# A GRU with a mixture of experts on one core: the input projection dealt out over other steps, and the copy of x in sixteen pieces

**Profiler page.** How to read it: one execution, slowest core, us unless ns; L and a number is a source line. 1 busy time by engine, 2 the same in 40 slices (tenths; PEclk the granted TensorE clock), 3 DMA queues, 4 the chain that set the end, 5 groups by cost and what they waited for, 6 DMA issues and landing times.

```text
span 1506.6 us, 88673 instructions
## 1 busy us (share of the span) xinstructions
PE 1407.2 (93%) x37792; PEld 1228.1 (82%) x37792; DVE 1039.6 (69%) x4102; ACT 899.9 (60%) x2321; POOL 414.3 (27%) x850
## 2 busy tenths in 40 slices
PE   1887878899999999999999999999999999998997
PEld 1887777888888888988888888888888888885664
DVE  6787778877767777677777777767777777764333
ACT  6776666555555555555566555655556655554664
POOL 1010112123322322223332223222333222326343
PEclk9898888899999999999999999999999999999999
DMA  8345512112212222112222122211222212223431
GB/s 293 99 150 150 155 62 49 32 25 46 42 38 45 46 46 39 36 43 45 40 46 39 39 47 46 40 37 41 46 39 46 39 39 47 39 39 79 60 48 16
DMA packets 98915, 88.64 MB, mean 59 GB/s; under 512 B 41311, under 2 KB 74079, under 8 KB 98528
## 3 DMA queue, kind: packets, MB, share of 16 engines
q0 software_dynamic: 17952, 33.64, 12.8%
q1 hardware_dynamic: 77408, 47.75, 11.2%
q10 hardware_dynamic: 3168, 1.57, 0.4%
HBM read 59.12 MB, written 35.72 MB: 63 GB/s over the span
## 4 chain that ended last, share of the span: by engine, by line
PE 83%; DVE 9%; issue 3%; DMA 2%; ACT 1%; POOL 1%; SPq 0%; DVEq 0%; POOLq 0%; ACTq 0%
PE gn_bank L1355 12%; PE gz_ps L1355 12%; PE b_ps L1377 9%; PE y_ps L1447 9%; PE a_ps L1411 8%; PE b_ps L1411 8%; PE gi_ps L1377 8%; PE gr_ps L1346 6%; PE gr_ps L1340 6%; DVE wexp L1032 2%; PE tr_ps L1425 2%; PE tr_ps L1435 1%; PE tr_ps L1467 1%; DVE npre L1062 1%; DVE gi L1014 1%
## 5 line engine op out<-in xcount | busy, mean ns | idle before, releaser
L1355 PE MATMUL gz_ps<-hlog,whh 128*128 128x32 f16 x8192 | 245.7, 177 | 1.3 <-issue 1.3
L1355 PE MATMUL gn_bank<-hlog,whh 128*128 128x32 f16 x8192 | 245.2, 177 | 0.9 <-issue 0.9
L617 POOL DMA_INDIRECT out_y<-work,mt x57 | 93.7, 1644 | 544.7 <-PE gz_ps L1355 291.3
L1355 PEld LDWEIGHTS gz_ps<-hlog,whh 128*128 128x128 f16 x8192 | 224.2, 96 | 1.6 <-issue 1.4
L1355 PEld LDWEIGHTS gn_bank<-hlog,whh 128*128 128x128 f16 x8192 | 224.3, 96 | 1.1 <-issue 1.0
L1377 PE MATMUL b_ps<-xs,wih 128*128 128x64 f16 x4896 | 168.7, 198 | 4.0 <-issue 3.9
L1340 PEld LDWEIGHTS gr_ps<-hlog,whh 128*128 128x128 f16 x4096 | 130.5, 96 | 49.0 <-DVE hlog L1075 30.2
L1340 PE MATMUL gr_ps<-hlog,whh 128*128 128x16 f16 x4096 | 141.4, 170 | 26.7 <-DVE hlog L1075 26.0
L1377 PEld LDWEIGHTS b_ps<-xs,wih 128*128 128x128 f16 x4896 | 160.3, 101 | 5.1 <-issue 4.2
L1447 PE MATMUL y_ps<-wexp,work 128*128 x639 | 159.3, 382 | 1.9 <-ACT work L843 1.9
L808 ACT ACTIVATE rs<-rpre,sc 128x64 f32<-128x64 f32 x256 | 88.0, 344 | 117.6 <-DVE rpre L1049 117.3
(11 more groups left out here) (205 smaller groups left out, 2540.7 us busy)
## 6 DMA issues: line engine op xcount, KB each, us to landing
wexp<-in_w_units SPq DMA_DIRECT2D x46, 256.0 KB, 4.1
out_y<-in_x_tok SPq DMA_DIRECT2D x4, 2048.0 KB
h_tok<-xrow SPq DMA_DIRECT2D x32, 256.0 KB, 2.2
x_raw<-in_x_feat SPq DMA_DIRECT2D x26, 256.0 KB
wexp<-in_w_hh SPq DMA_DIRECT2D x4, 768.0 KB, 6.8
wexp<-in_w_inproj SPq DMA_DIRECT2D x4, 768.0 KB, 12.0
wexp<-in_w_units SPq DMA_DIRECT2D x15, 192.0 KB, 4.5
x_raw<-in_x_feat ACTq DMA_DIRECT2D x6, 256.0 KB
```

The costliest lines, as they stand in the source:

```text
L617: pool.indirect_dma_start(out=out, out_offset=bass.IndirectOffsetOnAxis(ap=mt[:, j % RING, 0:1].bitcast(I32), axis=0), in_=ysc[y_slot(j)], ...
L1355: mm = pe.matmul(dst[:, j], whh[:, i, k, m * P:(m + 1) * P], h[:, k], start=False, stop=True, skip_group_check=True)
```

**Old kernel.**

| what | before |
|---|---|
| median of 3 runs | 1509.95 us |
| the profiled execution | 1508.42 us, span 1506.6 us |
| TensorE busy | 1407.2 us (93%) |
| VectorE busy | 1039.6 us (69%) |
| ScalarE busy | 899.9 us (60%) |
| the chain that ended last | TensorE 83%, VectorE 9%, "issue" 3%, DMA 2% |
| the copy of x, in_x_tok to out_y | 4 transfers of 2048 KB |
| DMA traffic, first ten slices of 37.7 us | 293, 99, 150, 150, 155, 62, 49, 32, 25, 46 GB/s |
| granted TensorE clock, the same slices | 0.9, 0.8, 0.9, 0.8, 0.8, 0.8, 0.8, 0.8, 0.9, 0.9 |

**Task.**

```python
def cell(h, x):                       # 256 steps, one after the other
    gi = x @ W_ih + b_ih              # the input projection: needs no h
    gh = h @ W_hh + b_hh
    i_r, i_z, i_n = jnp.split(gi, 3, axis=-1)
    h_r, h_z, h_n = jnp.split(gh, 3, axis=-1)
    r = jax.nn.sigmoid(i_r + h_r)
    z = jax.nn.sigmoid(i_z + h_z)
    n = jnp.tanh(i_n + r * h_n)
    return (1.0 - z) * n + z * h
...
scores = jnp.einsum('btd,ed->bte', x, Wg)
topk_s, topk_i = jax.lax.top_k(scores, TOP_K)
probs = jax.nn.softmax(topk_s, axis=-1)
...
for e in range(E):
    h = jax.nn.silu(jnp.einsum('btd,hd->bth', x, W1[e])) * jnp.einsum('btd,hd->bth', x, W2[e])
    y = y + w[..., e:e + 1] * jnp.einsum('bth,dh->btd', h, W3[e])
...
x = x + ffn(gru(cond_2048, x))
```

**Change tried.** For blocks 1 to 12 (made in steps 0 to 47) the 12 rows of the projection were done in steps 1, 2 and 3 of each four, 48 matmuls in each. Now odd blocks are done in steps 0, 1 and 2 of the four, 48 matmuls in each, and even blocks in all four steps, 36 matmuls in each. The banks change with that, the splitting of x moves one or two steps forward, and so does the load of the next x. The copy of x into the output is issued in sixteen transfers of 512 KB, at steps 4, 7, 10 to 49, instead of four of 2 MB at steps 10, 16, 22 and 30.

```diff
-    OUT_AT = (10, 16, 22, 30)
+    OUT_AT = tuple(range(4, 50, 3))
...
-        if i <= EARLY:
-            BATCHES += [(i, 0, GATE, 1, 1), (i, GATE, 2 * GATE, 0, 2), (i, 2 * GATE, M, 1, 3)]
+        if i > EARLY:
+            BATCHES += [(i, 0, HALF, 0, 2), (i, HALF, M, 1, 3)]
+        elif i % 2:
+            BATCHES += [(i, 0, GATE, 1, 0), (i, GATE, 2 * GATE, 1, 1), (i, 2 * GATE, M, 0, 2)]
         else:
-            BATCHES += [(i, 0, HALF, 0, 2), (i, HALF, M, 1, 3)]
+            BATCHES += [(i, s * M // BS, (s + 1) * M // BS, 1 - s % 2, s) for s in range(BS)]
...
     def x_low_at(t):
-        return t % GS == (4 if t < BS * EARLY else 5)
+        return t % GS == (3 if t < BS * EARLY else 5)
...
-                if t % GS == 5 and t < BS * EARLY:
+                if t % GS == 4 and t < BS * EARLY:
                     load_x(t // GS + 2)
                 if t % GS == 6 and t // GS + 2 < UNITS_X:
                     x_magnitude(t // GS + 2)
-                if t % GS == 4 and t // GS + 1 < UNITS_X:
+                if t % GS == (2 if t < BS * EARLY else 4) and t // GS + 1 < UNITS_X:
                     x_high(t // GS + 1)
```

**Predicted.** Late steps were taken as bound by TensorE, with early time (t below 48) added in full to the end; 5 us from gaps, 1 us from shorter steps and 4 us from the copy make 10 us, so 1500 us, range 1486 to 1510 us.

**Outcome.** The kernel needs nearly the same time, 0.35% less.

Before 1511.72 us, after 1507.84 us (medians of 22 runs each, taken side by side): the ratio is 0.9965, 95% interval 0.9952 to 0.9977, so 3.9 us by the medians and 5.3 us by the ratio. A second set of runs gave 0.9967 (0.9953 to 0.9980). The two profiled executions do not show it: their spans are 1506.6 us before and 1507.3 us after. Executions of one program scatter by about 10 us (1504.86 to 1516.76 before, 1501.58 to 1510.37 after), so single traces are good for waits that return in every trace, not for the sum.

A forecast was written before the change was run, and what follows sets the result against it.

The forecast's parts named there:

- 6 us were to come from the projection: Early steps, t below 48: 5 us from fewer gaps and slow batches, plus 1 us from steps shorter by 12 matmuls.
- 4 us from the copy: Early steps holding the four 2 MB copies: short copies with pauses should save about 4 us of TensorE's issue stalls.
- the gaps: Early steps without projection: TensorE idles, 1.74 us in one, waiting for VectorE's hlog; about half of those gaps remain.
- half of 0.65 us per slow batch: Batch behind each gap loses about 0.65 us per block, some 8 us in twelve blocks; 5 us counted as gained.
- every step shorter by 12 matmuls: Early steps: 12 fewer matmuls not worth the full 0.4 us, as VectorE sets part of the steps; 1 us added.
- a risk: Early steps, within the way to about 1520 us: the earlier scaling of x holds up ScalarE; slower had chance 0.08.
- beside the copies: TensorE's issue stalls, 4.09 us at once, 5.2 us in two gi_ps stalls, read as instructions arriving late during the copies.
- The counter-case: Early steps: gap in every step, clock low, 0.2 us more in 48 steps, about 1520 us; chance of slower 0.08.

**Why the prediction was right in direction and wrong in size.**

**Outcome and main cause.** The forecast was 10 us faster, 1500 us, of which 6 us were to come from the projection and 4 us from the copy. It became 3.9 us by the medians (ratio 0.9965, interval 0.9952 to 0.9977). The whole of it comes from the copy in sixteen pieces and from loading x a step earlier. With these two and the old projection the kernel ran at 0.9951 (0.9934 to 0.9969); with the new projection and neither of them at 1.0022 (1.0005 to 1.0038). The 0.9951 is 7.4 us, nearly the 8 us that leaving the copy out altogether brought.

**Right in part: the gaps halve, the slow batches do not.** The forecast saw an idle gap in one step of four, and a batch at a lower clock behind it: 2.21 us for 48 matmuls instead of 1.56. After the change the gap stands once in eight steps. But batches run slowly at other places too: of the thirteen slow pieces of batches in the profile after (over 40 ns per matmul), only four stand behind the empty step. Of the 1728 projection matmuls of blocks 1 to 12, 681 ran slowly in the profile before and 460 in the one after; over five traces of each plan it is 479 to 757 with the old and 460 to 648 with the new.

**Wrong: half of 0.65 us per slow batch, and the shorter batches, were counted as time off the path.** This is the step that failed, 6 us of the sum. The saving hardly came, and what came was mostly not on the path. The projection's busy time in blocks 1 to 12 fell from 70.4 to 68.5 us in the two profiles; the five traces of each plan lie at 68.4 to 72.1 us with the old and at 68.5 to 73.6 us with the new, with the same mean of 70.3 us. The 1 us for "every step shorter by 12 matmuls" had no ground, since the plan moves matmuls and leaves none out: of eight steps three lose 12, one loses 48, one gains 36 and one 48. TensorE's waits for VectorE stayed as long, too. That for the new hidden state alone rose from 20.5 to 26.4 us (75 to 290 us; 19.0 to 21.6 us in five traces with the old plan and all its products, 23.3 to 26.4 us in five with the new). But a wait of 4.7 to 5.3 us for the routing's result went away in exchange, and both together are 24.1 to 26.4 us with the old plan and 23.5 to 26.4 us with the new. Leaving out a third of the early projection's matmuls, half a microsecond of every batch, took 20.9 us of busy time away but brought only 4.1 us instead of 18 or more, and raised the wait for the hidden state to 33.7 us.

What sets many early steps is VectorE, which splits expert weights or x between one step's state and the next step's first reduction: in 28 of 47 early steps of the kernel before, and in 30 of the kernel after, it was still splitting when the matmuls for r had ended. Timelines of VectorE and of TensorE in the kernel after:

```profile
210.52 1.80 DVE L1035 SCALAR_TENSOR_TENSOR wexp<-wexp,prep_sc 128x704 f16<-128x704 f32 x2
212.24 0.28 DVE L1052 TENSOR_REDUCE rpre<-gr_ps 128x64 f32<-128x128 f32 x1
```

```profile
210.68 0.55 PE L1349 MATMUL gr_ps<-hlog,whh 128*128 128x32 f16 x16
```

The matmuls for r end at 211.23 us, the reduction of them starts at 212.24 us: VectorE was still splitting. Less filler work on TensorE would not have moved that reduction. The chain of waits had it in the kernel before too, in the early stretch: 9.3% for the weight splits of VectorE (line 1032), as much as for the larger part of the projection (line 1377 to b_ps, 9.2%), from 43 to 286 us. Where nothing else disturbs, the spread does save a little: steps 33 to 40 took 42.8 us in four of the five old traces (43.3 us in the fifth) and 42.1 to 42.7 us in the new ones.

**Missed: what the spread adds.** The scaling of x was moved into the step in which the odd block's last batch runs, and must wait for that batch: 2.9 us in three waits in the trace of the spread alone, 2.1 to 3.0 us in every trace with the spread (43 to 290 us) and nothing in those without. The forecast named this only as a risk. In sum the spread costs 1.5 us as the mean of four pairs of kernels, an estimate good to about 1.5 us. That this wait turns its small saving into a small cost fits in size, but was not tested by itself.

**Missed: the load of x.** The diff moved it from step 5 to step 4 of eight and the forecast gave this no term. In the kernel before, a 256 KB load of x was issued 5 us after a 2 MB copy, took 9.0 us, and ScalarE waited 3.5 us for it; the step's own sigmoid of r and TensorE's next projection came behind that, and the step took 7.79 us instead of 4.63 us after the change. The wait was 2.8 to 4.5 us in every trace with the late load and a copy, and at most 1.3 us with an early load or no copy. Putting only this line back cost 2.6 us by the medians (by the scatter of the single times I estimate that as good to about 2.5 us), and brought the wait back at 3.8 us; the mean over four pairs of kernels is 3.5 us. It was visible in the trace of before, as the one wait of ScalarE for a DMA in the early steps.

**Right in size, not in mechanism: the copy.** 4 us were forecast for it, 4.4 us is the mean of the four pairs with sixteen pieces against four; leaving out the copy altogether brought 8 us. But it was argued from TensorE's idle time without a reason in the profile ("issue"), read as instructions that arrive late beside the copies. The first half of that reading is right: 105 of the 106 such stalls of over 0.3 us in the eleven traces (43 to 290 us) stand a multiple of 256 TensorE instructions apart (weight loads and matmuls counted together), and 105 end 1.0 to 1.7 us after a 16 KB transfer of the instruction queue, as only 15% of random moments do. "Beside the copies" is right in a small part at most. The stalls did not clearly fall: in the window from 43 to 290 us they sum to 11.3, 16.1, 12.3 and 10.9 us in the traces with four transfers and all products, 13.7, 14.7, 10.4, 11.2 and 9.7 us in those with sixteen, and still 8.9 us with no copy. So the pieces do save time, in three of the four pairs 0.0036 to 0.0039 of it, but the agreement with the forecast's 4 us is luck. In the fourth pair, with the old projection and the late load of x, they saved nothing (0.9995). The wait for x does not explain that: it is nearly as long with pieces as with large transfers there (2.8 and 3.5 us), but also with the spread and the late load (3.8 and 4.0 us), where the pieces did save. Through which wait they save stays open: one trace of each kernel, with 10 us between executions of the same program, cannot tell it.

**The counter-case.** The forecast's strongest way to a slower kernel was a gap in every step with the clock low throughout. That did not happen: behind a slow batch of 36 (2.08 us) the next one ran in 1.22 us, 34 ns per matmul. The other part of it, the earlier scaling of x that holds up ScalarE, did happen.

**What to carry to other kernels.**

Before filler work is moved to where an engine idles, look at what the next step waits for at its start: if another engine's in-order work ends last there, the saved time only turns into a longer wait. Where a diff moves a load by one step as a side effect, price that move by the one DMA wait that it touches; it can be worth more than the part that the change is named after. Before idle time without a reason in the profile is priced, lay its ends beside the landings of the instruction queue. When a change has parts, run all combinations beside the same kernel before: here one part gains nothing and may cost, and the two that gain hide it.

**What the runs showed of the hardware.**

A load issued by one engine is slowed by a large copy issued by another. In the kernel before the 256 KB of x, issued by ScalarE, were on the way for 9.0 us behind SyncE's 2 MB; without the copy the same load was issued at 182.26 us and read at 187.50 us with no wait. The Trainium skill, "DMA: Bandwidth & Descriptors", section "Issuing engines are not separate DMA queues", says that such transfers run on the same 16 DMA engines and interleave; the trace agrees, with these 9.0 us against at most 5.2.

The low clock costs the projection much and the recurrence little. Windows of the kernel before around one batch of 48 in each state:

```profile
104.30:106.50 2.20, 2.20 (x44) 2.20 (x43) 1.49 (x7) 1.85 (x5) 0.00 (x0) 0.50 0.50 150
109.80:111.10 1.30, 1.30 (x48) 1.30 (x47) 1.04 (x5) 1.02 (x5) 0.90 (x5) 1.00 0.88 264
```

At the granted 0.50 (1.2 GHz) the 48 matmuls of 64 columns took 2.74 us, at 1.00 (2.4 GHz) 1.57 us. The 32 recurrent matmuls of 32 columns took 1.01 us at 0.50 and 0.95 us at 1.00.

By their places and their ends, the stalls of TensorE without a reason in the profile are waits for its own instructions. Idle time put down to "issue" came at places that lie a multiple of 256 of its instructions apart, and ended as a rule 1.2 to 1.6 us after 16 KB of the instruction queue had landed: in the kernel before the longest stall, 127.58 to 131.68 us, ended 1.47 us behind a transfer that landed at 130.21 us. Most such places pass without a stall: 7 of over 0.3 us stand beside 52 instruction transfers from 43 to 290 us. Why these and not others is not shown by any run here; with the copy gone they still sum to 8.9 us, in stalls of up to 2.2 us.

The kernel before itself had medians of 1511.72, 1508.85, 1512.19 and 1510.56 us in four sets, the last three on different chips, which is as much as the change is worth: only ratios within a set are compared above.
